# Two-layer cross-attention, 8 batches: four operand casts moved from VectorE to ScalarE, and the second layer's weight preparation reordered

**Profiler page.** The page is one execution under the profiler, slowest core; times in us unless marked ns, Lnnn a source line. Parts: engine busy times, 40 slices in busy tenths (PEclk is TensorE's granted clock), DMA queues, the critical chain, the costliest instruction groups (busy, mean ns, idle before and its releaser), DMA issues.

```text
span 81.6 us, 1757 instructions
## 1 busy us (share of the span) xinstructions
PE 72.8 (89%) x453; PEld 52.7 (65%) x453; DVE 63.8 (78%) x184; ACT 54.1 (66%) x158; POOL 43.4 (53%) x83
## 2 busy tenths in 40 slices
PE   4998499799698697999999999999999999999870
PEld 3855395585476565869848875775786749584640
DVE  3647878749999989799995997797688988886630
ACT  0722877709576599699998689369088597957320
POOL 5765217108398798987696265471912880603000
PEclk9999999999999999999999999999999999999999
DMA  1799899998000404000000020002002020202022
GB/s 25 226 249 252 266 281 201 279 232 306 15 0 4 129 4 129 4 0 0 8 0 0 0 64 0 0 4 64 0 8 64 0 68 0 63 1 64 8 64 64
DMA packets 5803, 6.42 MB, mean 79 GB/s; under 512 B 607, under 2 KB 4386, under 8 KB 5794
## 3 DMA queue, kind: packets, MB, share of 16 engines
q1 hardware_dynamic: 5332, 5.56, 25.0%
q0 software_dynamic: 160, 0.52, 2.4%
q10 hardware_dynamic: 302, 0.23, 0.9%
HBM read 5.26 MB, written 1.05 MB: 77 GB/s over the span
## 4 chain that ended last, share of the span: by engine, by line
PE 66%; DVE 16%; ACT 8%; issue 6%; DVEq 0%; ACTq 0%
PE WT L488 9%; PE WT L436 8%; PE bank L454 6%; PE S L422 5%; PE S L337 5%; PE S L423 5%; PE bank L414 4%; PE WT L500 4%; PE bank L512 4%; DVE cT_hl L787 3%; PE S L393 3%; PE bank L371 3%; PE S L394 3%; PE bank L407 2%; DVE cT_h L791 2%
## 5 line engine op out<-in xcount | busy, mean ns | idle before, releaser
L488 PE MATMUL WT<-w,ctxz 128*65 128x256 f32 x64 | 15.3, 381 | 0.0
L266 POOL TENSOR_TENSOR ctxz<-ctx_sb,rz 128x130 f32<-128x130 f32 x16 | 6.5, 404 | 13.0 <-DVE rz L714 13.0
L707 DVE TENSOR_REDUCE nmax<-S 128x2 f32<-128x512 f32 x16 | 10.9, 683 | 1.5 <-PE S L394 1.5
L740 DVE TENSOR_REDUCE nmax<-S 128x1 f32<-128x512 f32 x16 | 10.9, 683 | 1.4 <-PE S L423 1.4
L602 ACT ACTIVATE w<-S,nmax 128x512 f32<-128x512 f32 x16 | 11.0, 689 | 1.6 <-DVE nmax L740 1.2
L257 POOL TENSOR_TENSOR cT_hl<-ctxT_sb,cT_h 64x512 fp32r<-64x512 f32 x8 | 10.7, 1337 | 2.1 <-DVE cT_h L791 2.1
L488 PEld LDWEIGHTS WT<-w,ctxz 128*65 128x65 f32 x64 | 8.5, 137 | 5.2 <-issue 1.2
L393 PE MATMUL S<-g_hh,cT_hl 128*128 128x256 f32 x32 | 10.0, 333 | 0.9 <-ACT g_hh L622 0.3
L295 POOL TENSOR_TENSOR x1b<-x1g,bias_bc 128x256 f32<-128x256 f32 x8 | 5.8, 729 | 8.3 <-DVE o_sb L763 8.0
L582 ACT ACTIVATE w<-S,nmax 128x256 f32<-128x256 f32 x16 | 7.6, 472 | 3.9 <-DVE nmax L707 3.7
L436 PE MATMUL WT<-ident,w 128*128 128x128 f32 x64 | 9.4, 277 | 0.2
(11 more groups left out here) (99 smaller groups left out, 164.5 us busy)
## 6 DMA issues: line engine op xcount, KB each, us to landing
out<-o_sb SPq DMA_DIRECT2D x7, 128.0 KB, 1.8
ctx_sb<-in_ctx SPq DMA_DIRECT2D x4, 130.0 KB, 4.2
ctx_sb<-in_ctx SPq DMA_DIRECT2D x2, 260.0 KB, 8.2
xT_sb<-in_xT SPq DMA_DIRECT2D x4, 128.0 KB, 3.8
x_sb<-in_xr SPq DMA_DIRECT2D x4, 128.0 KB, 4.2
xT_sb<-in_xT SPq DMA_DIRECT2D x2, 256.0 KB, 6.6
ctxT_sb<-in_ctxT SPq DMA_DIRECT2D x2, 256.0 KB, 7.4
x_sb<-in_xr SPq DMA_DIRECT2D x2, 256.0 KB, 8.2
```

What stands on the lines that cost most here:

```text
L488: last = t.matmul(RT, ctxz[:, b % 2, c], w0[:, b % 2, c], start=(c == 0), stop=(c == NM - 1))
L707: v.tensor_reduce(nmax0[:, b % 2, 2 * h:2 * h + 2], S0[:, 2 * h:2 * h + 2], AX.X, ALU.max, negate=True).then_inc(nmax0_ready[h], 1)
L740: v.tensor_reduce(nmax1[:, b % 2, n:n + 1], S1[:, n], AX.X, ALU.max, negate=True).then_inc(nmax1_ready[n], 1)
```

**Starting point.**

| | us |
|---|---|
| median of 3 runs (83.41, 83.50, 85.04) | 83.5 |
| profiled execution, own time | 83.49 |
| its span | 81.6 |

**Task.**

```python
# layer 0
q = x @ Wq + bq;  k = ctx @ Wk + bk;  v = ctx @ Wv + bv
w = softmax(q @ k.T / sqrt(128), axis=tokens)
h = w @ v + x
h = (h - mean(h)) * rsqrt(var(h) + 1e-6) * gamma + beta
# layer 1
Q = h @ Wq1 + bq1;  K = ctx @ Wk1 + bk1;  V = ctx @ Wv1 + bv1
out = h + softmax(Q @ K.T / sqrt(128), axis=context) @ V @ Wo + bo
```

**Patch.** The upper cast of batches 2 to 5 is done by ScalarE, at the end of its rounds -2 to 1, with a semaphore of its own (`cT_ra`). The second layer's weight products are split: those of `bq1b` and `W1` go before y of batch 0 (round 2 of TensorE), those of `Wvo`, gamma and bias before y of batch 1 (round 3); both stood behind the scores of round 2. ScalarE copies the latter from PSUM one round earlier. VectorE scales `W1` behind the low part of G of batch 3 in the same round 3, where it stood ahead of the maximum of batch 2.

```diff
@@ -180,7 +180,7 @@
             return [sem(f"{name}_{h}") for h in range(2)]
 
 
-        cT_r, cT_r1 = sem("cT_r"), sem("cT_r1")
+        cT_r, cT_ra, cT_r1 = sem("cT_r"), sem("cT_ra"), sem("cT_r1")
         cT_ready = sem("cT_ready")
 
         g0_mm, g0_h, g0_l, g0_ready = sem("g0_mm"), sem("g0_h"), sem("g0_l"), sem("g0_ready")
@@ -353,6 +353,8 @@
                 pe.wait_ge(prep_dve, 2)
                 t.matmul(pbq1, pb[:, B_WQ1:B_WQ1 + E], pb[:, B_BETA:B_BETA + 1], start=True, stop=True)
                 t.matmul(pW1, pb[:, B_WQT1:B_WQT1 + E], pb[:, B_WKT1:B_WKT1 + R], start=True, stop=True).then_inc(prep_mm, 1)
+
+            def prepare_rows():
                 t.matmul(pWvo, pb[:, B_WVT1:B_WVT1 + 2 * L], pb[:, B_WO1:B_WO1 + E], start=True, stop=True)
                 t.matmul(pgamma, ones[0:1], rows_sb[0:1, E:2 * E], start=True, stop=True)
                 t.matmul(pbias, ones[:, :], rows_sb[:, 0:E], start=True, stop=False)
@@ -383,8 +385,11 @@
                 if b == 4:
                     pe.wait_ge(bias_rows_late, 1)
                 pe.wait_ge(cT_ready, b + 1)
+                if b < 2:
+                    pe.wait_ge(cT_r, b + 1)
+                elif b < EARLY:
+                    pe.wait_ge(cT_ra, b - 1)
                 if b < EARLY:
-                    pe.wait_ge(cT_r, b + 1)
                     pe.wait_ge(cT_r1, b + 1)
                 else:
                     pe.wait_ge(cT_hl_cast[load_of(b)], 16)
@@ -529,11 +534,13 @@
                 if_batch(mm_ynT, i - 4)
                 if_batch(mm_out, i - 7)
                 if_batch(mm_s1, i - 5, 0)
+                if i == 2:
+                    prepare_products()
+                if i == 3:
+                    prepare_rows()
                 if_batch(mm_y, i - 2)
                 if_batch(mm_s0, i, 1)
                 if_batch(mm_g1, i - 4)
-                if i == 2:
-                    prepare_products()
                 if_batch(mm_r1T, i - 6)
                 if_batch(mm_rT, i - 1, 0)
                 if_batch(mm_rT, i - 1, 1)
@@ -617,6 +624,10 @@
                 a.activation(yn[:, b % 2, n], y[:, b % 2, n], ACT.Identity, bias=shift[:, b % 2, n:n + 1],
                              scale=rstd[:, b % 2, n:n + 1]).then_inc(yn_ready[n], 1)
 
+            def round_cT_hl(b):
+                act.wait_ge(cT_in[load_of(b)], 16)
+                a.activation(cT_hl[L:2 * L, b], ctxT_sb[0:L, b * M:(b + 1) * M], ACT.Copy).then_inc(cT_ra, 1)
+
             def repeat_g0(b):
                 act.wait_ge(g0_l, b + 1)
                 a.activation(g0_hh[L:2 * L, b % 2], g0_hh[0:L, b % 2].bitcast(F32), ACT.Copy).then_inc(g0_ready, 1)
@@ -645,7 +656,7 @@
 
             for i in range(-3, B + 4):
                 if_batch(norm, i - 2, 1)
-                if i == 3:
+                if i == 2:
                     copy_weights()
                 if_batch(round_g0, i + 3)
                 if_batch(copy_r1T, i - 5)
@@ -657,6 +668,8 @@
                 if_batch(exp1, i - 3, 0)
                 if_batch(repeat_g0, i + 3)
                 if_batch(exp0, i + 2, 1)
+                if 2 <= i + 4 < EARLY:
+                    round_cT_hl(i + 4)
             copy_r1T_7(1)
             copy_r1T_7(0)
             act.wait_ge(o_7_ready[0], 1)
@@ -816,8 +829,6 @@
                     scale_bias()
                 if_batch(copy_rT, i - 3)
                 if_batch(norm, i - 5, 0)
-                if i == 3:
-                    scale_weights()
                 if_batch(invert_z1, i - 7)
                 if_batch(max0, i - 1, 0)
                 if_batch(copy_w1T, i - 7)
@@ -825,10 +836,13 @@
                 if_batch(max1, i - 6, 1)
                 if_batch(write_out, i - 8)
                 if_batch(low_g0, i)
+                if i == 3:
+                    scale_weights()
                 if_batch(max1, i - 6, 0)
                 if_early(round_cT_h1, i + 1)
                 if_batch(max0, i - 1, 1)
-                if_early(round_cT_hl, i + 1)
+                if 0 <= i + 1 < 2:
+                    round_cT_hl(i + 1)
                 if_batch(add_x, i - 3)
                 if_batch(invert_z0, i - 1, 0)
                 if_batch(low_g1, i - 5)
```

**Predicted.** VectorE was taken to limit 17.5 to 28 us, ahead of TensorE's full stretch. Of 4.2 us removed, about 2.1 plus some 0.2 us was to arrive, summed as 83.5 - 2.2 = 81.3 us, range 80.3 to 82.6.

**Outcome.** Faster: a run takes 4.0% less time than it did.

The kernel after takes 80.19 us (median of 4 runs, 79.97 to 82.05) against 83.5 us on record for the kernel before: ratio 0.960, 95% interval 0.955 to 0.965. That is 3.3 us less where 2.2 us were forecast, and 80.19 us lies just under the low end of the range, 80.3 us. The profiled execution took 80.06 us, with a span of 78.2 us. Some executions of each of these kernels run over 1.5% longer than its fastest, whatever the change (82.05 us is one); the ratios and intervals leave them out, and of the profiles only the one with the copies put back was taken in such an execution.

What follows compares the result with a forecast made beforehand.

Steps and rivals of the forecast that it cites:

- TensorE is only to be helped by an earlier start of its full stretch: TensorE, 33 to 61 us: busy 27.75 of 28.00 us, no matrix product removed, so only entering that stretch earlier can help.
- The wait of 1.71 us and one cast bring 2.1 us: VectorE before the full stretch: ending its idle before the weight scaling and one cast wins about 2.1 us by batch 2.
- GpSimd's chain lets only 0.2 us more through: After batch 2: GpSimd's in-order chain, some 4.4 us per batch, holds the rest; only some 0.2 us more reaches TensorE.
- The weight copies of ScalarE leave the end of the chain: ScalarE: copies one round earlier leave the chain's end, 0.5 us there, but delay G of batch 5 slightly.
- ScalarE has room for the casts: ScalarE: each cast costs about 0.6 us; it waited 3.7 us for VectorE's maxima, so it has room.
- The route to a slower kernel: ScalarE's casts and weight copies ahead of G's rounding make it the ramp's chain: four times 0.45 us, ending near 83.8 us.
- Another cast of VectorE may now meet the subtraction, 0.3 us: VectorE: a lower-row cast may now run beside GpSimd's 1.26 us subtraction; 0.3 us was taken back for it.

**Why the prediction had the direction right and the size too small.**

**The main cause.** TensorE's full stretch, in which it is busy for nearly all of 28 us, begins 3.4 us earlier, and nothing is given back behind it. Three things that held TensorE ahead of it went. The first is VectorE's wait of 1.71 us for a weight product, ahead of the maximum of batch 2. The second are casts of VectorE, of which two had run into a GpSimd subtraction (0.78 and 1.29 us instead of 0.42). Both reached TensorE through VectorE's later steps and through GpSimd's divisions and subtractions; without them the scores of batch 5 start 2.42 us earlier, counted from those of batch 2. The third is TensorE's own wait for three weight copies of ScalarE ahead of layer 1's first scores (0.83 us). With the casts alone the kernel took 81.7 us, with all but the casts 81.5 us, against 83.4 to 83.5 before and 80.2 with everything: 1.8 and 2.0 us, of which 3.3 arrive together.

**TensorE is only to be helped by an earlier start of its full stretch.** Right. It was busy for 27.69 us of the 28 from 33 us on, 27.75 before.

**The wait of 1.71 us and one cast bring 2.1 us.** Up to the scores of batch 3 the number came out, 2.09 us, but in part by luck. With the casts alone moved 0.37 us were won there. With the scaling late as well, but all weight products still ahead of these scores, it was 0.88 us. The remaining 1.21 us is TensorE's own weight products, which are only moved: four of the six stand behind the scores of batch 3 now and take 1.28 us there. At the scores of batch 4 the kernel after and the one with the products put back are level, 9.46 and 9.49 us. Won by then are 1.99 us: 1.22 by the casts alone, 0.74 more by the late scaling. What the wait's end is worth depends on where the scaling and the products stand. With the scaling alone put back, the wait was 0.54 us and the kernel took 80.8 us. With the products alone put back behind the scores, VectorE did not wait for them, and the kernel still took 81.4 us, since they delayed the product of w and ctx of batch 1 and with it VectorE by 0.5 us, and 1.23 us were lost between the scores of batches 4 and 5.

**GpSimd's chain lets only 0.2 us more through.** The size came near, 0.33 us between the scores of batch 3 and of batch 5, but that is what was left after TensorE had taken in 1.28 us of weight products there; the reason was wrong. With GpSimd's two DMA issues (0.74 and 0.62 us) taken out of these rounds GpSimd ran up to 0.7 us earlier and the kernel took 80.3 us, the same. What limits there is TensorE itself: it was busy for 10.04 of the 10.50 us from 17.5 to 28, against 8.77 before, and the chain that ended last does not leave it between 13 and 28.87 us. In the kernel before GpSimd did stand between VectorE and TensorE: the scores of batch 3 started 0.22 us behind its subtraction. The sum of GpSimd's work per batch (4.4 us) was set against VectorE's old 4.8 us, and never against TensorE's own. Beside this, the two terms, 2.1 and 0.2 us, make 2.3, where the sum has 2.2; measured up to the scores of batch 5 were 2.42.

**The weight copies of ScalarE leave the end of the chain.** This is the term that failed. The prediction named them, priced them at 0.5 us, set a small delay against them, and put nothing of it in the sum. They were worth 0.83 us from start to start of TensorE's products, and with the copies alone put back the kernel took 80.95 and 80.98 us, 0.8 to 0.9 us more. The row of the kernel before said so: the first score product of layer 1 had 0.48 us of idle, released by the bias copy, and it was the last wait ahead of TensorE's full stretch. It stayed whole whatever was won further up: from the scores of batch 5 to this product TensorE took 1.74 us in the kernel before, with the casts alone moved and with the copies alone put back, and 0.90 to 0.92 us in every kernel with early copies. With 0.83 us in the sum the forecast would have been 80.5 us, and 80.4 with the other two terms added up rightly. The rest to 80.2 is 0.13 us of the previous step and scatter: in the profiles the scores of batch 2, ahead of any effect, started 0.30 us earlier after than before.

**ScalarE has room for the casts.** Right. They took 0.63 us each, 0.6 was the estimate. They did delay the rounded G, for which VectorE waited 1.08 us, and through it the scores of batch 3, which start 0.10 us behind ScalarE's second copy of G; with the casts back on VectorE these scores came 0.16 us earlier. No run shows them to cost more. The route to a slower kernel, four casts and the copies eating the gain, did not happen; nor do its own terms reach the 83.8 us put on it, as 81.3 and four times 0.45 make 83.1.

**Another cast of VectorE may now meet the subtraction, 0.3 us.** In the kernel after it did not happen anew (the cast of batch 3 meets a subtraction in both kernels, 1.32 us before and 1.10 after), but by a narrow margin: the cast of batch 4 starts 0.07 us behind the end of a subtraction, that of batch 5 0.22 us ahead of the start of one. In three of the experiments one of them did meet it: 1.38 us with the four casts back on VectorE, 1.24 us with the scaling back, 1.31 us with the products back. So part of what each of these changes cost is this collision, set off by a shift of half a microsecond; how much of it, no run here separates. The Trainium skill, page "SBUF — State Buffer", section "Who interferes with whom", says that a VectorE copy or cast that can run in a two-port mode and a GpSimd instruction exclude each other, and that the one that issued first holds the ports while the other "fully blocks". The traces of this kernel agree: a cast that starts second takes 0.78 to 1.38 us, depending on how far the subtraction is, and ends some 0.3 us behind the subtraction's end, and where the cast starts 0.22 us ahead, it is the subtraction that takes longer, 1.45 instead of 1.26 us.

**What to carry to other kernels.**

When a ramp leads into a stretch that one engine fills, look first at the last wait of that engine ahead of it: here it cost more than its recorded length (0.48 us idle, 0.83 from start to start), and no gain further up made it shorter. When two kernels are compared by the start of one product, the engine must have the same work ahead of it in both; work that was only moved behind that point looks like a gain there (1.21 us at the scores of batch 3, 0.03 at those of batch 4). Weight preparation that nobody needs yet should not stand ahead of work in an in-order engine's list, neither as the scaling ahead of a maximum nor as a copy behind other work that the first user waits for. Before calling an engine the next limit, compare its work per round with that of every other engine, the matrix engine too.

**What the runs showed of the hardware that was not expected.**

A small shift in order can turn a 0.41 us cast into one of 1.2 to 1.4 us. Whether VectorE's cast or GpSimd's 1.26 us subtraction starts first, by 0.2 us, decided between 0.54 and 1.31 us for the cast; through the norm behind it, with VectorE 0.5 us late already, TensorE stood idle for 1.52 us, where the kernel after has 0.30 us at the same transpose. And an idle time of 0.48 us at TensorE was worth 0.83 us from start to start, as products that follow each other without a gap overlap in the records (0.25 us from G to S1, where G's two parts take 0.60).
